# A two-layer transformer kernel: another bank for one group's feed-forward layer, another order of all work, and 92 products whose results nobody reads

### What does this kernel compute?

```python
x = x + tanh(g_xattn[0]) * wkv(w, u, layernorm(x), ctx)                    # a scan over 128 positions
x = x + tanh(g_ffn[0]) * (relu(layernorm(x) @ sign(up).T * up_scale) @ sign(down).T) * down_scale * output_scale
x = x + tanh(g_xattn[1]) * attention(layernorm(x) @ wq.T, ctx and layernorm(x) @ wk.T, ... wv.T) @ wo.T
x = x + tanh(g_ffn[1]) * (shared_expert(xn) + sum of 3 of 7 routed experts, weighted)   # xn = layernorm(x)
# an expert is (silu(xn @ W1) * (xn @ Wg)) @ W2, with 256 x 256 matrices
```

### What was edited?

Three things are changed. Group 1's feed-forward layer (`second` is 1) takes the banks that the later groups use, `side[2]` and `side[1]`, where it used the two `h1` banks and `h2[0]`; waits that guarded those banks go or take the later groups' form. The table `AT` is new throughout. And 92 products of constants into the bank `expert_out`, the first 8 small and in plain fp32, the others 512 columns wide, are issued at ticks of the opening; nothing reads them.

```diff
+WARM_SMALL = 8
...
-    "ktr": (26, 106, 254, 462, 640, 820, 1002, 1178),
-    "ytr": (79, 194, 363, 542, 727, 896, 1078, 1247),
-    "ltr1": (109, 231, 398, 576, 757, 934, 1109, 1280),
-    "up": (116, 119, 122, 125, 247, 251, 259, 264, 411, ...
-    "dn": (129, 136, 141, 144, 269, 275, 297, 301, 427, ...
-    "ltr2": (164, 333, 499, ...
-    "qkv": (171, 175, 182, 347, 352, 356, ...
-    "h1": (286, 291, 304, 315, 360, 376, 403, 421, 455, ...
+    "warm": (26, 27, 28, 29, 30, 31, 32, 33, 75, 76, 77, 78, 79, 80, 81, 82, 83, 84, 85, 86, 87, 88, 89, 90, 91, 92,
+        93, 94, 95, 96, 97, 98, 99, 100, 101, 102, 103, 104, 105, 106, 107, 133, 134, 135, 136, 137, 138, 139, 140,
+        141, 142, 143, 144, 145, 146, 147, 148, 160, 161, 162, 163, 164, 218, 219, 220, 221, 222, 223, 224, 225,
+        226, 227, 228, 229, 230, 231, 232, 233, 234, 235, 236, 237, 238, 239, 240, 241, 249, 250, 251, 252, 253,
+        285),
+    "ktr": (34, 184, 327, 536, 725, 904, 1083, 1257),
+    "ytr": (108, 276, 450, 642, 829, 1002, 1181, 1350),
+    "ltr1": (149, 309, 495, 673, 859, 1035, 1212, 1378),
+    "up": (165, 169, 172, 177, 322, 330, 342, 354, 513, ...
+    "dn": (180, 189, 194, 197, 338, 358, 371, 381, 531, ...
+    "ltr2": (242, 416, 622, ...
+    "qkv": (254, 258, 261, 428, 437, 442, ...
+    "h1": (333, 348, 375, 390, 410, 458, 469, 499, 547, ...
...
         def up_bank(f, p):
             if f == 0:
                 return (bank_h1[0], bank_h1[1], side[2], side[0])[p]
-            return bank_h1[p % 2] if f == second else side[2]
+            return side[2]
 
         def dn_bank(f):
-            return bank_h2[0] if f == second else side[1]
+            return side[1]
...
+                for n in due("warm", tick):
+                    if n < WARM_SMALL:
+                        nc.tensor.matmul(bank_out[:, 0:2 * P], ident[:], ident[:].unsqueeze(1).to_broadcast([P, 2, P]), start=True,
+                                         stop=True, skip_group_check=True)
+                    else:
+                        if n == WARM_SMALL:
+                            pe.wait_ge(s["up_signed"], 1)
+                        nc.tensor.matmul(bank_out[:], up_sign[:, 0, 0:P], up_sign[:, :, 0:D], start=True, stop=True, skip_group_check=True)
...
-                    elif f == second:
-                        relu_through(pe, n - 4 if p < 2 else n - 2)
-                        if p == 0:
-                            pe.wait_ge(s["att_copied"], G)
-                        if p == 1:
-                            pe.wait_ge(s["x3_ready"], G)
                     elif p > 0:
                         relu_through(pe, n - 1)
-                    elif f > second:
+                    else:
                         pe.wait_ge(s["x1l"], f + 1)
+                        pe.wait_ge(s["expp"], G * f)
...
-                    if p == 0 and f > second:
+                    if p == 0 and f > 0:
                         pe.wait_ge(s["x3_ready"], G * f)
...
-                        relu_through(pe, PAIRS * (second + 1) - 1)
...
-                        pe.wait_ge(s["ffn_scaled"], second + 1)
```

More of the change, by code:

```diff
@@ L15 @@
 OWN_PIECES = 15
+WARM_SMALL = 8
 AT = {
-    "ld_x": (0, 28, 86, 204, 370, 550, 731, 903),
+    "ld_x": (0, 36, 114, 287, 461, 647, 834, 1011),
     "ld_wu": (1,),
-    "ld_v": (2, 80, 181, 336, 537, 724, 892, 1072),
+    "ld_v": (2, 109, 268, 435, 625, 804, 994, 1173),
+    "ld_up": (3, 4, 6, 7),
+    "stat0": (5, 120, 196, 312, 485, 659, 846, 1028),
+    "mv0": (8, 126, 257, 318, 491, 665, 852, 1034),
     "ld_gates": (9,),
-    "ld_rows": (24,),
-    "ld_up": (3, 4, 6, 7),
-    "ld_keys": (36, 195, 364, 543, 716, 889, 1061, 1235),
@@ L25 @@
[L25 to L30, removed]
+    "w_row": (10,),
+    "rstd0": (11, 130, 263, 321, 494, 669, 856, 1037),
     "chan0": (12,),
     "chan_exp": (13,),
-    "chan": (25,),
[L34 to L48, removed]
[6 rows of a table removed]
-    "ktr": (26, 106, 254, 462, 640, 820, 1002, 1178),
@@ L56 @@
[L56 to L65, removed]
@@ L66 @@
-    "y_raw": (67, 174, 330, 531, 712, 883, 1066, 1239),
-    "y_first": (75, 179, 334, 535, 721, 887, 1068, 1242),
-    "ytr": (79, 194, 363, 542, 727, 896, 1078, 1247),
[11 rows of a table removed]
[L80 to L90, removed]
[8 rows of a table removed]
-    "qkv": (171, 175, 182, 347, 352, 356, 509, 515, 520, 691, 697, 702, 865, 870, 876, 1040, 1043, 1048, 1215, 1217,
[7 rows of a table removed]
@@ L107 @@
-    "rowinv": (202, 373, 552, 726, 904, 1073, 1245, 1407),
[12 rows of a table removed]
[L120 to L140, removed]
[4 rows of a table removed]
-    "tanh": (293, 298, 342, 348, 372, 395, 413, 429, 458, 476, 500, 511, 553, 573, 592, 607, 632, 653, 679, 688,
-        733, 754, 768, 781, 814, 831, 855, 899, 907, 933, 949, 965, 995, 1005, 1036, 1069, 1090, 1107, 1124, 1139,
-        1167, 1179, 1210, 1243, 1261, 1278, 1295, 1310, 1330, 1349, 1372, 1382, 1414, 1428, 1441, 1450, 1462, 1471,
-        1489, 1503, 1516, 1525, 1534, 1543),
@@ L149 @@
-    "act": (296, 302, 345, 351, 377, 397, 417, 431, 460, 480, 507, 514, 560, 575, 594, 608, 635, 659, 682, 692, 737,
[7 rows of a table removed]
-    "gated": (313, 317, 346, 355, 380, 404, 420, 436, 464, 484, 510, 519, 564, 583, 597, 616, 641, 665, 690, 696,
-        740, 761, 777, 790, 819, 844, 866, 905, 916, 943, 957, 974, 1000, 1015, 1042, 1082, 1096, 1115, 1129, 1148,
-        1172, 1198, 1218, 1253, 1270, 1286, 1300, 1313, 1343, 1360, 1380, 1405, 1419, 1433, 1444, 1453, 1468, 1478,
-        1494, 1510, 1519, 1528, 1537, 1546),
@@ L161 @@
-    "ghi": (316, 321, 350, 357, 385, 406, 423, 440, 467, 489, 513, 522, 569, 585, 599, 620, 644, 670, 693, 701, 745,
-        764, 779, 794, 821, 850, 868, 910, 919, 945, 960, 978, 1003, 1019, 1046, 1085, 1099, 1117, 1131, 1151, 1174,
-        1202, 1221, 1255, 1271, 1288, 1302, 1315, 1345, 1364, 1384, 1406, 1420, 1437, 1445, 1456, 1469, 1480, 1497,
-        1512, 1520, 1529, 1538, 1547),
-    "glo": (320, 326, 353, 359, 387, 410, 426, 443, 471, 492, 516, 525, 574, 589, 601, 622, 648, 673, 695, 704, 748,
-        765, 782, 796, 825, 853, 873, 913, 923, 951, 963, 980, 1006, 1023, 1049, 1086, 1103, 1121, 1133, 1154, 1176,
-        1206, 1224, 1257, 1273, 1292, 1304, 1316, 1346, 1368, 1388, 1410, 1422, 1439, 1448, 1458, 1472, 1484, 1500,
-        1513, 1523, 1532, 1541, 1549),
@@ L169 @@
-    "out": (328, 344, 366, 389, 407, 425, 439, 449, 495, 506, 548, 565, 582, 598, 623, 634, 667, 683, 728, 743, 758,
-        770, 792, 802, 847, 886, 901, 922, 940, 956, 976, 986, 1029, 1059, 1084, 1100, 1114, 1130, 1147, 1156, 1204,
-        1234, 1256, 1272, 1285, 1301, 1319, 1334, 1359, 1371, 1404, 1421, 1432, 1443, 1454, 1461, 1482, 1492, 1511,
-        1518, 1527, 1536, 1545, 1550),
-    "acc": (337, 349, 374, 394, 412, 428, 445, 453, 503, 541, 557, 572, 587, 603, 627, 637, 677, 725, 735, 752, 766,
-        778, 798, 806, 860, 897, 908, 931, 947, 962, 982, 990, 1041, 1079, 1089, 1106, 1119, 1135, 1153, 1160, 1216,
-        1251, 1263, 1277, 1290, 1306, 1325, 1338, 1367, 1398, 1409, 1426, 1438, 1447, 1459, 1465, 1490, 1509, 1515,
-        1522, 1531, 1540, 1548, 1551),
@@ L177 @@
-    "st_out": (456, 639, 809, 993, 1164, 1341, 1466, 1552),
-    "score": (362, 532, 708, 880, 1054, 1229, 1399),
-    "max": (365, 545, 717, 890, 1062, 1236, 1402),
-    "expp": (368, 547, 719, 894, 1065, 1238, 1403),
-    "ptr": (375, 551, 732, 906, 1088, 1260, 1408),
-    "pt_copy": (378, 556, 736, 912, 1092, 1265, 1412),
-    "pv": (381, 561, 738, 917, 1094, 1269, 1413),
-    "att_copy": (391, 567, 747, 925, 1102, 1275, 1417),
-    "wo": (393, 571, 751, 928, 1105, 1276, 1418),
-    "x3": (399, 578, 759, 938, 1110, 1281, 1423),
+    "shift0": (14, 151, 270, 328, 502, 671, 857, 1042),
@@ new lines @@
+    "scan_consts": (15,),
+    "ld_dn": (16, 18, 19, 22),
+    "norm0": (17, 156, 300, 429, 614, 808, 991, 1170),
+    "sign_up": (20, 23, 35, 37),
+    "ramp0": (21,),
+    "ld_rows": (24,),
+    "chan": (25,),
+    "warm": (26, 27, 28, 29, 30, 31, 32, 33, 75, 76, 77, 78, 79, 80, 81, 82, 83, 84, 85, 86, 87, 88, 89, 90, 91, 92,
[4 rows of a table added]
+    "ktr": (34, 184, 327, 536, 725, 904, 1083, 1257),
+    "ld_att": (38, 40, 41),
+    "exp_a": (39, 195, 331, 539, 727, 907, 1086, 1260),
+    "exp_b": (42, 198, 347, 546, 728, 912, 1091, 1265),
@@ new lines @@
+    "q_scan": (43, 199, 335, 542, 729, 911, 1090, 1264),
+    "ld_keys": (44, 277, 452, 649, 836, 1009, 1188, 1356),
+    "gates": (45,),
+    "ld_vals": (46, 297, 481, 676, 860, 1038, 1213, 1379),
+    "den": (47, 203, 353, 551, 732, 916, 1095, 1269),
+    "eav": (48, 243, 340, 549, 733, 915, 1094, 1268),
+    "ld_wo": (49,),
+    "ld_router": (50,),
+    "den_inv": (51, 54, 63, 67, 210, 212, 216, 244, 357, 361, 370, 380, 562, 576, 584, 587, 741, 747, 759, 764, 935,
+        944, 948, 960, 1114, 1123, 1127, 1139, 1288, 1297, 1301, 1313),
@@ new lines @@
+    "ebv": (52, 214, 368, 558, 736, 920, 1099, 1273),
+    "sign_dn": (53, 56, 59, 61),
```

(101 more changed lines are left out.)

### Where does the old version spend its time?

How to read it: one execution, slowest core, us unless ns; L and a number is a source line. 1 busy time by engine, 2 the same in 40 slices (tenths; PEclk the granted TensorE clock), 3 DMA queues, 4 the chain that set the end, 5 groups by cost and what they waited for, 6 DMA issues and landing times.

```text
span 494.2 us, 9848 instructions
## 1 busy us (share of the span) xinstructions
PE 451.0 (91%) x3616; PEld 439.6 (89%) x3616; DVE 331.1 (67%) x738; ACT 238.2 (48%) x494; POOL 222.2 (45%) x228
## 2 busy tenths in 40 slices
PE   0065977999999999999999999999999999999996
PEld 0064867999999999999999999999999999999996
DVE  3949679855489735986398736964598536645654
ACT  5466783544554463445554464545454453432321
POOL 1678847533463354633462454434462343122332
PEclk9998889999999999999999999999999999999999
DMA  5993200010001100020002000010000000000000
GB/s 146 352 344 98 85 1 0 23 48 19 23 0 34 54 1 24 1 66 20 23 2 65 24 0 23 25 43 1 23 1 21 23 2 23 1 1 0 23 1 21
DMA packets 26782, 20.83 MB, mean 42 GB/s; under 512 B 2928, under 2 KB 26736, under 8 KB 26736
## 3 DMA queue, kind: packets, MB, share of 16 engines
q1 hardware_dynamic: 26736, 20.21, 13.3%
HBM read 18.11 MB, written 2.10 MB: 41 GB/s over the span
## 4 chain that ended last, share of the span: by engine, by line
PE 88%; POOL 3%; SPq 2%; DVE 2%; issue 1%; DMA 1%; ACT 1%; DVEq 0%; ACTq 0%; POOLq 0%
PE h L481 39%; PE side L481 25%; PE expert_out L481 19%; PE side L475 3%; DMA att_lo_raw<-in_wvT_in 1%; POOL hid_lo L925 1%; POOL att_lo L899 1%; SPq L454 1%; PE side L507 1%; PE side L542 1%; POOL rstd_w L864 0%; SPq L451 0%; POOL rstd L864 0%; ACT xn L694 0%; DVE q_state L1049 0%
## 5 line engine op out<-in xcount | busy, mean ns | idle before, releaser
L928 POOL TENSOR_TENSOR gated_lo<-gated_lo_raw,gated_hi 128x512 fp32r<-128x512 f32 x64 | 86.3, 1348 | 128.7 <-ACT gated_hi L689 128.7
L481 PE MATMUL h<-xmh,moe_hi 128*128 128x256 f32 x512 | 84.8, 288 | 1.8 <-issue 1.8
L1192 DVE SCALAR_TENSOR_TENSOR x<-expert_out,wgt,x 128x256 f32<-128x256 f32 x112 | 49.0, 479 | 48.9 <-PE expert_out L481 48.1
L481 PE MATMUL h<-xml,moe_hi 128*128 128x256 f32 x512 | 81.4, 281 | 0.0
L481 PE MATMUL h<-xmh,moe_lo 128*128 128x256 f32 x512 | 81.3, 281 | 0.0
L689 ACT ACTIVATE gated_hi<-gated_lo_raw 128x512 fp32r<-128x512 f32 x66 | 41.6, 631 | 73.1 <-DVE gated_lo_raw L1177 72.1
L481 PEld LDWEIGHTS h<-xmh,moe_hi 128*128 128x128 f32 x512 | 69.5, 188 | 2.6 <-issue 2.2
L481 PEld LDWEIGHTS h<-xml,moe_hi 128*128 128x128 f32 x512 | 69.5, 189 | 0.0
L481 PEld LDWEIGHTS h<-xmh,moe_lo 128*128 128x128 f32 x512 | 69.4, 188 | 0.0
L1172 DVE SCALAR_TENSOR_TENSOR gated_lo_raw<-gated_lo_raw,h 128x512 f32<-128x512 f32 x64 | 43.6, 681 | 34.8 <-ACT gated_lo_raw L853 34.8
L853 ACT ACTIVATE gated_lo_raw<-h 128x512 f32<-128x512 f32 x64 | 38.1, 595 | 58.8 <-PE h L481 34.9
(11 more groups left out here) (211 smaller groups left out, 836.7 us busy)
## 6 DMA issues: line engine op xcount, KB each, us to landing
moe_lo_raw<-in_W SPq DMA_DIRECT2D x14, 256.0 KB, 6.4
xw<-in_x SPq DMA_DIRECT2D x8, 256.0 KB, 3.1
vT<-in_ctxT_in SPq DMA_DIRECT2D x16, 128.0 KB, 2.4
keys<-in_ctxT_in SPq DMA_DIRECT2D x16, 128.0 KB, 2.4
values<-in_ctx_in SPq DMA_DIRECT2D x8, 256.0 KB, 2.7
out<-x SPq DMA_DIRECT2D x8, 256.0 KB, 2.1
moe_lo_raw<-in_Wg SPq DMA_DIRECT2D x7, 256.0 KB, 6.4
up_sign_raw<-in_upT_in SPq DMA_DIRECT2D x4, 256.0 KB, 4.5
```

The source lines that it names most:

```text
L481: last = nc.tensor.matmul(dst, a, b, start=(part == 0 and i == 0), stop=(part == parts - 1 and i == len(steps) - 1), skip_group_check=True)
L928: nc.gpsimd.tensor_tensor(gated_lo[:, n % 2], act_buf[:, n % 2], f32(gated_hi[:, n % 2]), ALU.subtract).then_inc(s["glo_done"], 1)
L1192: last = nc.vector.scalar_tensor_tensor(x23[g % 2][:, b], bank_out[:, b * D:(b + 1) * D], wgt[:, b, e - 1:e], x23[g % 2][:, b], ALU.mult, ...
```

### What were the times without the change?

| | before |
|---|---|
| time, median of 3 runs | 495.48 us (495.0 to 497.12) |
| the profiled execution | 496.61 us, its span 494.2 us |
| TensorE busy | 451.0 us (91%), 3616 products |
| VectorE busy | 331.1 us (67%) |
| ScalarE busy | 238.2 us (48%) |
| GpSimd busy | 222.2 us (45%) |
| granted TensorE clock, mean | 0.989 |

### What was expected?

TensorE was taken to bound the kernel once it runs densely, leaving the opening's waste to win. Summing 2.5 + 3 + 5 - 3 = 7.5 us off 495.48 us gave 488.0 us, range 484.5 to 493.5.

### What happened to the run time?

The kernel needs nearly the same time, 0.38% less.

| | before | after |
|---|---|---|
| median, us (9 runs each) | 495.92 | 494.08 (493.67 to 495.46) |
| ratio to before | 1 | 0.9962, 95% interval 0.9952 to 0.9973 |
| span of the profiled execution, us | 494.2 | 493.0 |
| TensorE busy, us | 451.0 | 473.7 |
| VectorE, ScalarE, GpSimd busy, us | 331.1, 238.2, 222.2 | 327.8, 237.8, 223.2 |

The kernel became 0.4% faster, 1.8 us and not the 7.5 us forecast. TensorE's busy time rose by 22.7 us because the idle products (the added ones whose results nobody reads) count as busy: they take 27.6 us in the timeline. Without them TensorE is busy for 446.1 us, 4.9 us less than before. Most of this is the clock: two stretches of the opening alone, the up products and query, key and value, took 3.4 us less.

A forecast was written before the change was run, and what follows sets the result against it.

The forecast's parts named there:

- the very first: Dense stretch from 84.97 us on: no real gap in TensorE, its cost left alone, so time moves only by the opening's waste.
- The chain of the opening: Group 0's chain up to the transpose at 65.53 us, after which its expert products can begin; forecast near 60 us.
- 2.5 us for the order: Group 0's chain in the opening: group 1's work and weight splitting leave from ahead of its small steps, saving 2.5 us.
- 3 us for the clock: Group 0's chain in the opening: idle products fill waits, four products take 0.63 to 0.71 us, not 1.20; about 3 us.
- The 5 us of waste from 65.53 to 84.97 us: Between these times, with banks apart, expert products fill group 1's waits, so the 5 us wasted could go.
- 3 us given back: Same stretch: group 1's up products wait for one bank and more of its vector work falls there, costing 3 us.

### Why was the prediction wrong?

**The main cause.** The opening did gain, 5.5 us of finished products at 130 us against the 7.5 us forecast, but the new order of the later groups gave most of it back. Shown by a run: with the changed kernel's opening (order, banks and idle products) up to 130 us and the old order behind it, the kernel took 490.79 us, and the ratio to before was 0.9897 against 0.9962 of the whole change, 3.2 us better. At like granted clocks the difference is about 4 us: at 0.996 that kernel took 489.6 and 490.11 us, and the changed one at 0.997 took 493.67 to 493.98 us (two and three executions). The step that failed is the very first: "What that stretch costs, the change leaves alone: the products and their order by kind stay." The table is new for all eight groups, and the forecast reckoned only with its beginning. That TensorE was busy 100.00 us in 100 meant that the old order fed it, not that any order would.

**How the later order loses.** One place of the changed kernel in full, from the chain of work that ended last, in order of time (start, duration, piece):

```profile
198.70 1.41 PE expert_out L489 x12
...
201.42 0.17 DVE chosen L1165
201.59 0.07 DVE gated_lo_raw L1186
...
202.15 0.16 DVE red L1168
...
202.59 0.16 DVE red L1171
202.75 1.12 DVE p_state L1061
203.87 1.12 DVE wgt L1177
...
205.53 0.48 DVE x L1201
...
206.15 1.66 PE expert_out L489 x12
```

The output of the first routed expert lies in the one bank `expert_out` from 200.1 us on. VectorE may add it up only with its routing weight (`wgt`), which stands behind another group's scan (`p_state`, 1.12 us), and so the next output product waits. The weight's own instruction took 1.20 us there; in the kernel with the new opening and the old order it took 0.22 us, behind other work (VectorE's timeline of that kernel):

```profile
209.94 0.22 DVE L1357 SCALAR_TENSOR_TENSOR wgt<-chosen,half_gate,red 128x16 f32<-128x16 f32 x1
```

The waits of TensorE behind 125 us, in the changed kernel (waiter, releaser, us in total, times, longest):

```profile
PE expert_out L489 <- DVE x L1201: 2.3, 4, 1.1
PE side L483 <- DVE xml L963: 0.6, 1, 0.6
PE h L489 <- DVE gated_lo_raw L1181: 0.4, 1, 0.4
```

and in the kernel with the old order behind the new opening:

```profile
PE expert_out L669 <- DVE x L1381: 1.1, 1, 1.1
```

That is 3.3 against 1.1 us. With the shortest gaps counted, TensorE's idle time there is 3.6 against 1.1 us, 2.5 us of the 3.2 us by the ratios (and of the 4.4 us by the lead). The rest shows no idle time: from 200 to 300 us the changed kernel's TensorE worked on 807 products where it was 826 before, 19 products or about 2.3 us at 0.12 us each, with 1.02 us of idle time. Which waits make up the rest was not isolated. That the scan ahead of the weight makes the wait shown here was read from the trace, not tested.

**The chain of the opening: 2.5 us for the order and 3 us for the clock, forecast; 3.6 us came** (the transpose ahead of the experts at 61.96 and not 65.53 us).
- The clock in the feed-forward layer: right. The eight up groups took 3.84 us and not 6.13 us. (What counts is the distance between groups, 0.47 us and not 0.85; the durations of 0.63 to 0.71 and 1.20 us, which the forecast set against each other, overlap.)
- The clock in query, key and value: partly. 24 idle products end at 41.4 us, then TensorE is idle for 2.39 us and the first of these products again stand 0.85 us apart; the stretch took 5.59 us where 4.74 us is what it takes at the full clock. Without its idle products the changed kernel took 496.33 us (ratio 0.9997), 1.7 us more; in its trace the transpose ahead of the experts came at 64.62 us. So the idle products gave this chain 2.7 us, forecast 3, and order and banks only 0.9 us, forecast 2.5: here the term for the order was sized too high.
- The order: 5.2 us of lead at the last down product (35.96 us and not 41.12 us at its end) shrank to 1.9 us at the next transpose. The last down product in the kernel before:

```profile
40.49 0.63 PE L481 MATMUL side<-down_sign,gated_lo 128*128 128x256 f32 x4
```

  VectorE's timeline of the changed kernel shows why:

```profile
35.74 1.64 DVE L1048 TENSOR_TENSOR_SCAN q_state<-decay,ea 128x512 f32<-128x512 f32 x1
37.31 0.66 DVE L1103 TENSOR_TENSOR x<-side,down_row 128x512 f32<-128x512 f32 x1
37.89 1.14 DVE L1053 TENSOR_TENSOR q_state<-q_state,eb 128x512 f32<-128x512 f32 x1
38.95 1.77 DVE L1107 TENSOR_TENSOR x<-x 128x512 f32<-128x512 f32 x1
```

  Group 1's scan and sum stand between group 0's operations: at this spot the new order does not put group 0's chain first. With these two moved behind group 0's statistics the time fell to 492.22 us, ratio 0.9909. The forecast took it that group 1's work had gone from ahead of the chain's small steps; the table of ticks (199 and 203, ahead of 205) said otherwise. The two are not all of it: from the start of the last down product to the transpose it still took 6.9 us, and 5.2 us before. There VectorE's sum (`x<-x`) took 1.40 us and not 0.69, and GpSimd's first step behind the statistics 1.54 us and not 0.70.
- GpSimd is the other holder of this chain: with idle products added to the old order alone, the kernel took 495.40 us, ratio 0.9988, as seven weight splits (9.60 us) stood ahead of the scaling of group 1's rows that TensorE's queue waited for.

**The 5 us of waste from 65.53 to 84.97 us, less 3 us given back.** Right in kind and in size. Expert products now fill the waits of group 1's up products, the idle time from 75 to 100 us fell from 2.8 to 0.9 us, and the lead grew from the 3.6 us of the chain to between 5.5 and 6.4 us. VectorE and GpSimd hardly stalled TensorE there: in the changed kernel the only waits from 67 to 100 us are 0.30 us for a split and 0.64 us for VectorE's step of an expert. That the separate banks earn this is not shown: no run has the new order with the old banks.

**The clock.** The changed kernel's up products, which begin at 26.24 us with and without idle products, stood 0.85 us apart behind a wait and 0.47 us apart behind idle products. The Trainium skill, in "TensorE: Matmul & The Clock Gate", section "What's actually happening", says that the default state is throttled and activity releases the throttle; this case agrees.

### What carries over to other kernels?

Where one table orders the whole program, compare the old and the new order in the stretch that was already full, before counting the opening's gain: a stretch that is 100% busy has little to win and, as here, 3 us to lose. Splicing the two orders at one point (one kernel's beginning, the other's rest) tells in one run where a reordering wins and where it loses, and here gave a kernel better than both. Work that only keeps the clock up pays only as far as the other engines' queues let the faster products move the chain: 0.6 us in the old order and 1.7 us in the new one.

### What did the runs show of the hardware?

- An idle gap of 2.39 us between idle products and the next transpose was followed by products at 1.2 GHz, in the changed kernel and in the one with its opening and the old order; with a gap of 0.66 us at the same place (the kernel with two operations later) or 0.72 us (the old order with idle products) the granted clock stayed at 2.4 GHz. This is one trace of each kernel. A gap alone does not settle it: behind 2.14 us ahead of the experts' transpose the products stood 1.00 us apart in the changed kernel and 0.55 us in the one without idle products.
- The same kernel is granted the clock differently from execution to execution: 0.986 to 0.997 in the mean for the changed kernel, with 495.46 us at 0.986 and 493.67 to 493.98 us at 0.997.
- The granted clock of the first 35 us cannot be read from the profile of the kernel before: it shows 1.00 from 26 to 36 us, while the up products stand 0.85 us apart, as they do later in that trace at 1.2 GHz.
- An fp32 addition on VectorE of 128x512 elements, both inputs in SBUF, took 1.77 us at 38.95 us, while GpSimd ran three splits (34.57 to 40.17 us), and 0.69 us in the kernel before (at 41.91 us), where GpSimd's side was lengthened instead: three splits from 39.18 us on took 4.54 us. Three splits took 3.72 us at 20.42 us of that kernel, and 5.60 us in the changed one. The Trainium skill, in "GPSIMD Engine Reference", section "Specifications", says that GpSimd's SBUF interfaces are shared with VectorE, with contention when a VectorE instruction has two SBUF inputs; these durations agree.
